# Turning the row sums to columns: fp32 matmuls replaced by fp32r ones over a cast and a remainder, in an eight-core graph attention kernel

## The chip, the cores and the metric

The kernel runs as one program on all 8 cores of one Trainium2 chip. Each core has TensorE (PE, the matmuls; PEld is its weight loads), VectorE (DVE), ScalarE (ACT), GpSimd (POOL) and SyncE (SP, which here only issues DMAs). The metric is the device time of the slowest core in microseconds (us); lower is better. Times shown are medians of several executions. The profile is that of one execution, on its slowest core, core 1.

## The reference

`x` is 3327 x 512, `adj` a sparse 0/1 matrix of 3327 x 3327 (both `adj_a` and `adj_b`).

```python
type_sum = adj @ x
attn_a = sigmoid(concat([type_sum, x], 1) @ Wa.T + ba)      # one number for each node
attn_b = sigmoid(concat([type_sum, x], 1) @ Wb.T + bb)
h = x @ W_sa
scores = (h @ a_sa[0, :512])[:, None] + (h @ a_sa[0, 512:])[None, :]
e = where(adj != 0, exp(-leaky_relu(scores, 0.01)), 0)
x_a = (e / (e.sum(1, keepdims=True) + 1e-5)) @ h
x_b = adj @ (x @ W_gcnb) + b_gcnb
out = layernorm(x + sigmoid(attn_a * x_a + attn_b * x_b))
```

## The kernel before

Each core computes 416 nodes of its own (`OWN`) against all nodes in 26 tiles of 128. The layout is transposed: the 512 features lie on partitions in four blocks (`KT`), a core's own nodes along the free dimension. Precision is kept by splitting each fp32 operand into an fp32r cast (`_hi`) and an fp32r remainder (`_lo`): ACT writes the cast, DVE subtracts it from the source, and PE multiplies hi x hi, hi x lo and lo x hi.

**Opening.** PE builds the vectors of the attention scores; `left` on DVE makes `l_col`, the left scores of the own nodes, on partitions in four columns of 104 (`CH`); these are spread over all partitions into `l_row` (L426).

**Main loop**, j from 0 to 25. PE adds tile j to `z1` = (e x) in four PSUM banks (L568 to L570, 12 matmuls) and tile j + 6 to `z2` = (adj x) in the other four (L536, 8 matmuls). ACT makes the exponentials and casts, DVE the masks, the remainders, the running sum `esum` and the right scores. The order on every engine is the order of the code; semaphores join the engines. SP and POOL issue the loads into rings.

**Turn to the output.** `sum_rows` (L582, L585, L586) makes five rows of 416 in `gate_bank`, the last bank of `z2`: for each own node the two gates' sums by the casts of the gate weights, the two by their remainders, and the sum of e (the denominator). ACT copies these rows to the tile `rows` (L457); a sixth row of `rows` is l, brought by a DMA from `l_row` (L286). `turn_rows` (L596) then turns them to columns, one plain fp32 matmul for each of the four output chunks (one of 32 nodes, three of 128): the stationary operand is `rows`, 6 partitions by 32 or 128 nodes, the moving one `fold`, 6x4, which adds the weights' cast and remainder row of each gate. The result is four columns a chunk: two gate sums, the denominator, and l. PE runs `project_low` on `z2` (L603 to L607, the products for the chunk of 32 nodes) ahead of the turn and `project_low` on `z1` (the same lines) behind it, and then `project` (L614 to L616) for chunk 1, 2 and 3, each with `z2` and then `z1`; the last `z1` product is in two halves.

DVE takes the `z1` remainders (L806), the L809 cast, four dots of the gates with x (L674), the gate sum (L820) and the gates (L823, L825). ACT adds `gates` = exp (L464) and `row_up` = exp of l, from PSUM (L465), which scales the 1e-5 of the denominator (L828). For each chunk DVE then mixes: `gated_p2` (L844, L847), `mix` (L856, L859), ACT's tanh (L476), `add_row` (L866), the statistics (L871 to L879) and the normalisation, and SP stores. `x_own` is loaded again with the own rows in the order of the output chunks (L294, seven DMAs by the table `RESIDUAL`), for the last steps and for the gate dots.

## Time and profile before

| what | us |
|---|---|
| median of 3 runs | 143.78 |
| lowest, highest | 143.53, 144.46 |
| the profiled execution | 143.68 |
| its span, first to last instruction | 141.9 |
| PE busy in it | 133.9 |
| DVE busy | 116.1 |
| ACT busy | 75.2 |
| POOL busy | 24.1 |

Busy times overlap between engines. The span is that of the slowest core; those of the eight cores lie between 140.8 and 141.9 us. The mean granted clock of TensorE on the cores was 0.985 to 0.997 of full speed. Matmuls are pipelined, so that a matmul's length (0.35 to 0.40) is more than the step from one to the next, which is what it costs; the same holds, less so, for DVE and ACT. A bracket at a row's end is idle time of the engine just before it and what ended that. All line numbers are those of the kernel before.

### The profile page before, as it was taken

What the parts mean: (1) busy time and instruction counts of PE and PEld (TensorE: products, weight loads), DVE (VectorE), ACT (ScalarE), POOL (GpSimd) and SP (SyncE); (2) the same over time, 40 slices, a digit from 0 to 9 for tenths busy, and PEclk for the clock granted to TensorE, in tenths of its full rate; (3) what the DMA queues carried; (4) which work ended last, traced back from release to release, by engine and by line L of the source; (5) the groups of instructions that cost most, each with busy time, mean ns of one, the idle gap of its engine ahead of it and who ended that gap; (6) DMA issues with size and microseconds to landing.
All of it is one profiled execution on the core that took longest, in us unless ns stands there. A gap on an engine that the chain in (4) does not pass through costs nothing.

```text
span 141.9 us, 2185 instructions; the slowest of 8 cores (140.8 to 141.9 us)
## 1 busy us (share of the span) xinstructions
PE 133.9 (94%) x692; PEld 124.4 (88%) x692; DVE 116.1 (82%) x254; ACT 75.2 (53%) x155; POOL 24.1 (17%) x64
## 2 busy tenths in 40 slices
PE   7989999999999999999999999999999999999920
PEld 7947989899999999999999999999999756888920
DVE  0734989999999898998999999998899197778772
ACT  3334645566666766556656565575450285912361
POOL 7960001112211111111000000000000000035580
PEclk9999999999999999999999999999999999999996
DMA  2899999895554546484815152610000000000014
GB/s 100 207 295 341 275 321 338 227 271 143 139 141 133 140 128 143 125 221 128 245 51 187 66 175 65 204 54 0 2 0 0 0 5 0 2 2 18 10 64 148
DMA packets 11407, 18.15 MB, mean 128 GB/s; under 512 B 1859, under 2 KB 5443, under 8 KB 11395
## 3 DMA queue, kind: packets, MB, share of 16 engines
q1 hardware_dynamic: 7363, 12.11, 29.6%
q0 software_dynamic: 3744, 5.54, 14.4%
q10 hardware_dynamic: 288, 0.36, 0.7%
q8 instruction: 5, 0.08, 0.2%
q14 instruction: 7, 0.06, 0.1%
HBM read 17.15 MB, written 0.85 MB: 127 GB/s over the span
## 4 chain that ended last, share of the span: by engine, by line
PE 83%; DMA 5%; DVE 5%; ACT 2%; issue 1%; SPq 1%; DVEq 0%; ACTq 0%
PE bank L536 20%; PE bank L568 13%; PE bank L570 13%; PE bank L569 13%; DMA q<-w_sa_t_dram 5%; PE bank L616 4%; PE bank L614 4%; PE bank L615 4%; PE bank L545 2%; PE bank L552 2%; PE bank L605 1%; PE bank L582 1%; PE bank L607 1%; ACT u L374 1%; DVE product L674 1%
## 5 line engine op out<-in xcount | busy, mean ns | idle before, releaser
L568 PE MATMUL bank<-e_hi,x_hi 128*128 128x416 f32 x104 | 36.6, 352 | 0.1
L570 PE MATMUL bank<-e_hi,x_lo 128*128 128x416 f32 x104 | 36.4, 350 | 0.0
L569 PE MATMUL bank<-e_lo,x_hi 128*128 128x416 f32 x104 | 36.4, 350 | 0.0
L386 ACT ACTIVATE e_hi<-u,c_col 128x416 fp32r<-128x416 f32 x26 | 16.7, 644 | 31.6 <-DVE u L709 28.1
L536 PE MATMUL bank<-adj,x_lo 128*128 128x416 f32 x80 | 28.1, 351 | 0.0
L536 PE MATMUL bank<-adj,x_hi 128*128 128x416 f32 x80 | 28.0, 350 | 0.0
L312 POOL DMA_DIRECT2D adj<-adj_t_dram x26 | 14.1, 561 | 50.0 <-DVE u L709 34.8
L568 PEld LDWEIGHTS bank<-e_hi,x_hi 128*128 128x128 f32 x104 | 19.5, 188 | 0.6 <-DVE e_lo L714 0.5
L569 PEld LDWEIGHTS bank<-e_lo,x_hi 128*128 128x128 f32 x104 | 19.5, 188 | 0.2
L570 PEld LDWEIGHTS bank<-e_hi,x_lo 128*128 128x128 f32 x104 | 19.5, 188 | 0.2
L680 DVE TENSOR_TENSOR x_lo<-stage,x_hi 128x512 fp32r<-128x512 f32 x22 | 15.2, 691 | 3.5 <-ACT x_hi L363 3.5
L374 ACT ACTIVATE u<-l_row,r_col 128x416 f32<-128x416 f32 x26 | 16.7, 643 | 1.6 <-DVE r_col L674 1.5
L714 DVE SCALAR_TENSOR_TENSOR e_lo<-u,c_col,e_hi 128x416 fp32r<-128x416 f32 x26 | 16.8, 646 | 0.6 <-ACT e_hi L386 0.5
L729 DVE SCALAR_TENSOR_TENSOR esum<-u,c_col,esum 128x416 f32<-128x416 f32 x26 | 16.8, 647 | 0.0
L709 DVE SCALAR_TENSOR_TENSOR u<-adj,u 128x416 f32<-128x416 f32 x26 | 15.2, 585 | 0.7 <-ACT u L374 0.6
L536 PEld LDWEIGHTS bank<-adj,x_lo 128*128 128x128 f32 x80 | 15.0, 188 | 0.1
L536 PEld LDWEIGHTS bank<-adj,x_hi 128*128 128x128 f32 x80 | 15.0, 188 | 0.1
L674 DVE CUSTOM_DVE_ANT_0 product<-stage,v_r 128x512 bf16<-128x512 f32 x22 | 15.0, 684 | 0.0
L348 POOL TENSOR_TENSOR moment<-moment,factor 128x1 f32<-128x1 f32 (+1 forms) x11 | 3.7, 335 | 62.4 <-DVE moment L879 61.8
L363 ACT CAST x_hi<-stage 128x512 fp32r<-128x512 f32 x22 | 13.3, 605 | 0.5 <-DMA stage<-x_dram 0.5
L495 PE MATMUL bank<-y 128*128 128x128 f32 x36 | 7.0, 370 | 1.0 <-DVE y L743 1.0
L495 PEld LDWEIGHTS bank<-y 128*128 128x128 f32 x36 | 6.8, 282 | 1.1 <-DVE y L743 1.0
(134 smaller groups left out, 184.1 us busy)
## 6 DMA issues: line engine op xcount, KB each, us to landing
stage<-x_dram SPq DMA_DIRECT2D x22, 256.0 KB, 3.1
adj<-adj_t_dram POOLq DMA_DIRECT2D x26, 208.0 KB, 6.6
x_own<-x_dram SPq DMA_DIRECT2D x4, 256.0 KB, 8.9
stage<-w_gcnb_dram SPq DMA_DIRECT2D x4, 256.0 KB, 3.9
stage<-w_sa_dram SPq DMA_DIRECT2D x4, 256.0 KB, 3.1
q<-w_sa_t_dram SPq DMA_DIRECT2D x3, 256.0 KB, 5.3
w_row<-w_gate_row_dram SPq DMA_DIRECT2D x2, 256.0 KB, 16.3
out_dram<-y SPq DMA_DIRECT2D x2, 256.0 KB, 2.1
```

The lines of the kernel that those rows point to most:

```text
L312: nc.gpsimd.dma_start(adj[:, j % ADJ_RING, :], adj_t[j]).then_inc(adj_loaded[j % ADJ_RING], 16)
L374: nc.scalar.activation(u[:, j % U_RING, :], l_row[:, :], ACT.Exp, bias=r_col[:, j:j + 1]) \
L386: nc.scalar.activation(e_hi[:, j % E_RING, :], u[:, j % U_RING, :], ACT.Copy, scale=c_col[:, j:j + 1]) \
L536: ins = nc.tensor.matmul(z2[k][:, 0:OWN], part[:, d], adj[:, j % ADJ_RING, :], start=(j == 0 and part is hi), stop=(j == LAST and part is lo))
L568: nc.tensor.matmul(z1[k][:, 0:OWN], hi[:, d], e_hi[:, s, :], start=(j == 0), stop=False)
L569: nc.tensor.matmul(z1[k][:, 0:OWN], hi[:, d], e_lo[:, s, :], start=False, stop=False)
L570: ins = nc.tensor.matmul(z1[k][:, 0:OWN], lo[:, d], e_hi[:, s, :], start=False, stop=(j == LAST))
L674: nc.vector.tensor_tensor_reduce(product[0:in0.shape[0], len(dots) % 2, :], in0, in1, 1.0, 0.0, ALU.mult, ALU.add, accum).then_inc(done, 1)
L680: nc.vector.tensor_tensor(lo, raw(n), hi.bitcast(F32), ALU.subtract).then_inc(lo_ready, 1)
L709: nc.vector.scalar_tensor_tensor(w, adj[:, j % ADJ_RING, :].bitcast(F32), 0.0, w, ALU.not_equal, ALU.min).then_inc(masked, 1)
L714: nc.vector.scalar_tensor_tensor(e_lo[:, j % E_RING, :], w, c, e_hi[:, j % E_RING, :].bitcast(F32), ALU.mult, ALU.subtract).then_inc(e_lo_ ...
L729: nc.vector.scalar_tensor_tensor(esum[:, :], w, c, esum[:, :], ALU.mult, ALU.add).then_inc(esum_steps, 1)
```

## The change

The tile `rows` becomes fp32r with the cast rows on partitions 0 to 4 (ACT, as before) and the remainder rows on partitions 32 to 36 (new, DVE, behind the L809 cast); the partitions between are zeroed once by POOL. `fold_w`, fp32r, has the fold matrix at 0 and again at 32, made by four small additions on DVE in the main loop at j = 6, where POOL made the two halves of `fold` in the opening. The turn's four matmuls have 64 partitions and fp32r operands. The sixth row, l, goes: seven small DMAs on SP, in front of the seven of `x_own`, lay `l_col` out by output chunk in `l_own`, and ACT makes `row_up` from it after the main loop, in front of its copy of `esum`. The turn waits for `rows_lo_ready` where it waited for `l_moved`.

```diff
--- before.py
+++ after.py
@@ -41,6 +41,7 @@
 WARM = 12
 FILL = 3
 ROWS = 5
+FOLD = 32
 
 
 def own_layout(nodes):
@@ -130,8 +131,9 @@
         gate_w = sb("gate_w", [P, KT, ROWS], F32R)
         den_col = sb("den_col", [P, ROWS])
         den_w = sb("den_w", [P, ROWS], F32R)
-        rows = sb("rows", [P, OWN])
-        fold = sb("fold", [P, 4])
+        rows = sb("rows", [P, OWN], F32R)
+        fold_w = sb("fold_w", [P, 4], F32R)
+        l_own = sb("l_own", [P, CHUNKS])
         gate_x = sb("gate_x", [P, CHUNKS, 2])
         gate_sum = sb("gate_sum", [P, CHUNKS, 2])
         gates = sb("gates", [P, CHUNKS, 2])
@@ -160,7 +162,7 @@
         gate_bank = z2[CHUNKS - 1]
         sums_flat = gate_bank[:, OWN:OWN + 4 * CHUNKS]
         row_sums = sums_flat.rearrange("p (c g) -> p c g", c=CHUNKS)
-        gate_ps, den_ps, l_ps = row_sums[:, :, 0:2], row_sums[:, :, 2], row_sums[:, :, 3]
+        gate_ps, den_ps = row_sums[:, :, 0:2], row_sums[:, :, 2]
 
 
         own_loaded = [sem(f"own_loaded{c}") for c in range(CHUNKS)]
@@ -182,8 +184,9 @@
         exp_done, masked, esum_steps, e_hi_ready, e_lo_ready, z1_steps, z2_steps = (
             sem(n) for n in ("exp_done", "masked", "esum_steps", "e_hi_ready", "e_lo_ready", "z1_steps", "z2_steps"))
 
-        gate_x_ready, fold_ready, rows_summed, rows_ready = (
-            sem(n) for n in ("gate_x_ready", "fold_ready", "rows_summed", "rows_ready"))
+        gate_x_ready, fold_w_ready, rows_zero, rows_summed, rows_hi_ready, rows_lo_ready, l_own_zero = (
+            sem(n) for n in ("gate_x_ready", "fold_w_ready", "rows_zero", "rows_summed", "rows_hi_ready",
+                             "rows_lo_ready", "l_own_zero"))
         den_col_ready, esum_hi_ready, esum_lo_ready = (
             sem(n) for n in ("den_col_ready", "esum_hi_ready", "esum_lo_ready"))
         gate_hi_ready, gate_lo_ready, x_dots, raised, columns_summed, gate_adds, gate_exp, gate_den, gates_ready = (
@@ -282,14 +285,16 @@
                 sp.dma_start(gate_bias[:, g:g + 1], b_gate[g].to_broadcast([P, 1])).then_inc(vectors_loaded, 16)
             sp.dma_start(bias_row[:, :], b_gcnb.to_broadcast([P, D])).then_inc(vectors_loaded, 16)
             sp.dma_start(gate_col[:, :, :], w_gate_col).then_inc(vectors_loaded, 16)
-            sp.wait_ge(l_row_ready, 1)
-            sp.dma_start(rows[ROWS:ROWS + 1, :], l_row[ROWS:ROWS + 1, :]).then_inc(l_moved, 16)
             for n in range(CHUNKS + STAGES, len(PIECES)):
                 load(n)
             sp.wait_ge(hi_ready, CHUNKS)
             sp.wait_ge(lo_ready, CHUNKS)
             sp.wait_ge(l_dots, CHUNKS)
             sp.wait_ge(r_dots, CHUNKS)
+            sp.wait_ge(l_own_zero, 1)
+            for c, row, first, among, count in RESIDUAL:
+                sp.dma_start(l_own[row:row + count, c:c + 1], l_col[among:among + count, first:first + 1]) \
+                    .then_inc(l_moved, 16)
             for c, row, first, among, count in RESIDUAL:
                 sp.dma_start(x_res[row:row + count, c, :], x[first, among:among + count, :]).then_inc(res_loaded, 16)
             for c in range(CHUNKS - 1):
@@ -317,10 +322,8 @@
             nc.gpsimd.affine_select(out=ident[:, :], in_=ident[:, :], compare_op=ALU.not_equal, fill=1.0, base=0,
                                     pattern=[[-1, P]], channel_multiplier=1).then_inc(ident_ready, 1)
             pool.wait_ge(ident_ready, 1)
-            nc.gpsimd.tensor_tensor(fold[0:ROWS + 1, 0:2], ident[0:ROWS + 1, 0:2], ident[0:ROWS + 1, 2:4], ALU.add) \
-                .then_inc(fold_ready, 1)
-            nc.gpsimd.tensor_tensor(fold[0:ROWS + 1, 2:4], ident[0:ROWS + 1, 4:6], ident[0:ROWS + 1, 6:8], ALU.add) \
-                .then_inc(fold_ready, 1)
+            nc.gpsimd.memset(l_own[:, :], 0.0).then_inc(l_own_zero, 1)
+            nc.gpsimd.memset(rows[0:2 * FOLD, :].bitcast(F32), 0.0).then_inc(rows_zero, 1)
             nc.gpsimd.memset(den_col[:, 0:ROWS - 1], 0.0).then_inc(den_col_ready, 1)
             nc.gpsimd.memset(den_col[:, ROWS - 1:ROWS], 1.0).then_inc(den_col_ready, 1)
             nc.gpsimd.memset(esum[:, :], 0.0).then_inc(consts_ready, 1)
@@ -446,6 +449,8 @@
                     take_z2(j - TAKE_Z2)
 
 
+            act.wait_ge(l_moved, 16 * len(RESIDUAL))
+            nc.scalar.activation(row_up[:, :], l_own[:, :], ACT.Exp, scale=-SLOPE / STEEP).then_inc(row_up_ready, 1)
             act.wait_ge(esum_steps, TILES)
             act.wait_ge(z1_steps, TILES - E_RING + 1)
             nc.scalar.copy(e_hi[:, TILES % E_RING, :], esum[:, :]).then_inc(esum_hi_ready, 1)
@@ -454,7 +459,8 @@
             for k in range(KT):
                 nc.scalar.copy(z1_hi[:, k, 0:OWN], z1[k][:, 0:OWN]).then_inc(z1_hi_ready, 1)
             act.wait_ge(rows_summed, 1)
-            nc.scalar.copy(rows[0:ROWS, :], gate_bank[0:ROWS, 0:OWN]).then_inc(rows_ready, 1)
+            act.wait_ge(rows_zero, 1)
+            nc.scalar.copy(rows[0:ROWS, :], gate_bank[0:ROWS, 0:OWN]).then_inc(rows_hi_ready, 1)
             for c in range(EARLY_DOTS // 2):
                 raise_own(c)
             act.wait_ge(p2_done, 1)
@@ -462,7 +468,6 @@
             nc.scalar.copy(shifted[0][0:LOW, :], z2[0][LOW:2 * LOW, :]).then_inc(p2_shifted, 1)
             act.wait_ge(gate_adds, 1)
             nc.scalar.activation(gates[:, :, :], gate_sum[:, :, :], ACT.Exp, scale=-1.0).then_inc(gate_exp, 1)
-            nc.scalar.activation(row_up[:, :], l_ps, ACT.Exp, scale=-SLOPE / STEEP).then_inc(row_up_ready, 1)
             gated_bias(0)
             act.wait_ge(p1_done, 1)
             nc.scalar.copy(shifted[1][0:LOW, :], z1[0][LOW:2 * LOW, :]).then_inc(p1_shifted, 1)
@@ -588,13 +593,13 @@
 
             def turn_rows():
 
-                pe.wait_ge(rows_ready, 1)
-                pe.wait_ge(fold_ready, 2)
-                pe.wait_ge(l_moved, 16)
+                pe.wait_ge(rows_hi_ready, 1)
+                pe.wait_ge(rows_lo_ready, 1)
+                pe.wait_ge(fold_w_ready, 4)
                 pe.wait_ge(sums_zero, 1)
                 for c in range(CHUNKS):
-                    ins = nc.tensor.matmul(row_sums[0:COUNT[c], c, :], rows[0:ROWS + 1, ROW0[c]:ROW0[c] + COUNT[c]],
-                                           fold[0:ROWS + 1, :], start=True, stop=True)
+                    ins = nc.tensor.matmul(row_sums[0:COUNT[c], c, :], rows[0:2 * FOLD, ROW0[c]:ROW0[c] + COUNT[c]],
+                                           fold_w[0:2 * FOLD, :], start=True, stop=True)
                 ins.then_inc(columns_summed, 1)
 
             def project_low(into, hi, h, done):
@@ -788,6 +793,11 @@
                 for n in range(split_until(j - 1), split_until(j)):
                     split_lo(n)
                 if j == FIRST_GATE:
+                    for r in (0, FOLD):
+                        for g in range(2):
+                            here = r + 4 * g
+                            nc.vector.tensor_tensor(fold_w[r:r + FOLD, 2 * g:2 * g + 2], ident[r:r + FOLD, here:here + 2],
+                                                    ident[r:r + FOLD, here + 2:here + 4], ALU.add).then_inc(fold_w_ready, 1)
                     dve.wait_ge(vectors_loaded, 16 * 6)
                     dve.wait_ge(gate_hi_ready, 1)
                     nc.vector.tensor_tensor(gate_w[:, :, 2:4], gate_col[:, :, :], gate_w[:, :, 0:2].bitcast(F32),
@@ -808,6 +818,9 @@
             dve.wait_ge(z1_lo_ready, KT)
             nc.vector.tensor_copy(z1_hi[:, :, OWN:OWN + LOW], z1_lo[:, :, OWN - LOW:OWN].bitcast(F32)) \
                 .then_inc(z1_low_ready, 1)
+            dve.wait_ge(rows_hi_ready, 1)
+            nc.vector.tensor_tensor(rows[FOLD:FOLD + ROWS, :], gate_bank[0:ROWS, 0:OWN], rows[0:ROWS, :].bitcast(F32),
+                                    ALU.subtract).then_inc(rows_lo_ready, 1)
             for n in range(EARLY_DOTS, 2 * CHUNKS):
                 gate_dot(n)
             dve.wait_ge(x_dots, 2 * CHUNKS)
```

On PE, at the turn, two `project_low` calls around it. Before:

```order
L607 MATMUL bank<-w_hi,z_hi 64x512
L596 MATMUL bank<-fold,rows 32x4 [waits l_moved,sums_zero,fold_ready,rows_ready]
L596 MATMUL bank<-fold,rows 128x4 x3
L603 MATMUL bank<-w_hi,x_hi 64x512 [waits z1_low_ready,z1_lo_ready]
L605 MATMUL bank<-w_lo,x_hi 32x512 x2
```

and after the change:

```order
L612 MATMUL bank<-w_hi,z_hi 64x512
L601 MATMUL bank<-fold_w,rows 32x4 [waits fold_w_ready,sums_zero,rows_lo_ready,rows_hi_ready]
L601 MATMUL bank<-fold_w,rows 128x4 x3
L608 MATMUL bank<-w_hi,x_hi 64x512 [waits z1_low_ready,z1_lo_ready]
L610 MATMUL bank<-w_lo,x_hi 32x512 x2
```

The place and the number of matmul instructions stay; the operands and one of the waits differ.

On DVE, from the `z1` remainders to the first of the last four gate dots. Before:

```order
L806 TENSOR_TENSOR x_lo<-bank,x_hi 128x416 [waits z1_hi_ready] x4
L809 CAST x_hi<-x_lo 128x4x32 [waits z1_lo_ready]
L674 ISA product,gate_x<-x_own,w_row 128x512 [waits x_dots]
L674 ISA gate_x 128x1
```

and after the change:

```order
L816 TENSOR_TENSOR x_lo<-bank,x_hi 128x416 [waits z1_hi_ready] x4
L819 CAST x_hi<-x_lo 128x4x32 [waits z1_lo_ready]
L822 TENSOR_TENSOR rows<-bank,rows 5x416 [waits rows_hi_ready]
L679 ISA product,gate_x<-x_own,w_row 128x512 [waits x_dots]
L679 ISA gate_x 128x1
```

One instruction stands between, and the dots and all behind them come after it.

On ACT, from the last two `z2` copies (L391) to the rows copy. Before:

```order
L391 CAST z_hi<-bank 128x416 [waits z2_steps] x2
L451 CAST e_hi<-esum 128x416 [waits z1_steps,esum_steps]
L455 CAST x_hi<-bank 128x416 [waits z1_steps]
```

and after the change:

```order
L394 CAST z_hi<-bank 128x416 [waits z2_steps] x2
L453 ACTIVATE row_up<-l_own 128x4 [waits l_moved]
L456 CAST e_hi<-esum 128x416 [waits z1_steps,esum_steps]
L460 CAST x_hi<-bank 128x416 [waits z1_steps]
```

The `row_up` exponential has moved from behind the gates' one to here, with a wait for the seven DMAs.

## Rows read from the trace of the kernel before

**Rows 1.** page: the span, first line of the profile

```profile
span 141.9 us, 2185 instructions; the slowest of 8 cores (140.8 to 141.9 us)
```

**Rows 2.** chain of work that ended last, in order of time: start, length, what

```profile
132.73 0.23 PE bank L616
135.86 0.49 DVE y L859
```

**Rows 3.** timeline of PE, start, length, engine, line, operation, out<-in

```profile
114.22 0.39 PE L603 MATMUL bank<-w_hi,z_hi 128*64 128x512 f32 x1
114.45 0.62 PE L605 MATMUL bank<-w_lo,z_hi 128*32 128x512 f32 x2
...
115.84 0.40 PE L607 MATMUL bank<-w_hi,z_hi 128*64 128x512 f32 x1
...
117.07 0.45 PE L603 MATMUL bank<-w_hi,x_hi 128*64 128x512 f32 x1
117.36 0.63 PE L605 MATMUL bank<-w_lo,x_hi 128*32 128x512 f32 x2
```

**Rows 4.** timeline of PE's weight loads around the turn; [idle before <-releaser]

```profile
116.17 0.89 PEld L596 LDWEIGHTS bank<-fold,rows 6*32 6x32 f32 x8 [0.42 <-issue]
...
116.32 0.29 PEld L596 LDWEIGHTS bank<-fold,rows 6*128 6x128 f32 x2
...
116.87 0.19 PEld L596 LDWEIGHTS bank<-fold,rows 6*128 6x128 f32 x1
```

**Rows 5.** timeline of PE's weight loads, the other fp32 matmul, in the opening

```profile
18.34 0.36 PEld L525 LDWEIGHTS bank<-y,ones 128*128 128x128 f32 x2
```

**Rows 6.** timeline of DVE, from the end of the sums to the last mix

```profile
113.09 2.08 DVE L806 TENSOR_TENSOR x_lo<-bank,x_hi 128x416 fp32r<-128x416 f32 x4 [3.43 <-ACT x_hi L455]
115.21 0.23 DVE L809 CAST x_hi<-x_lo 128x128 fp32r<-128x128 f32 x1
115.35 0.69 DVE L674 CUSTOM_DVE_ANT_0 product<-x_own,w_row 128x512 bf16<-128x512 f32 x1
...
119.99 0.74 DVE L844 SCALAR_TENSOR_TENSOR q<-stage,gates,q 32x512 f32<-32x512 f32 x1 [0.52 <-ACT q L401]
...
130.22 0.75 DVE L859 SCALAR_TENSOR_TENSOR y<-bank,alpha,q 128x512 f32<-128x512 f32 x1 [0.30 <-PE bank L616]
...
134.43 0.48 DVE L859 SCALAR_TENSOR_TENSOR y<-bank,alpha,q 128x256 f32<-128x256 f32 x1 [0.41 <-PE bank L616]
```

**Rows 7.** timeline of ACT, the two copies beside the new activation and rows

```profile
105.82 0.54 ACT L451 CAST e_hi<-esum 128x416 fp32r<-128x416 f32 x1 [0.26 <-PE bank L570]
...
114.42 0.50 ACT L457 COPY rows<-bank 5x416 f32<-5x416 f32 x1
```

**Rows 8.** timeline of DVE, steady loop, at FIRST_GATE

```profile
47.08 0.16 DVE L793 TENSOR_TENSOR gate_w<-gate_col,gate_w 128x8 fp32r<-128x8 f32 x1
47.16 0.58 DVE L709 SCALAR_TENSOR_TENSOR u<-adj,u 128x416 f32<-128x416 f32 x1
47.66 0.69 DVE L674 CUSTOM_DVE_ANT_0 product<-stage,v_r 128x512 bf16<-128x512 f32 x1
...
48.83 0.65 DVE L714 SCALAR_TENSOR_TENSOR e_lo<-u,c_col,e_hi 128x416 fp32r<-128x416 f32 x1
```

**Rows 9.** timeline of PE, the steady loop, start of tile 8's attention sum

```profile
53.56 0.35 PE L568 MATMUL bank<-e_hi,x_hi 128*128 128x416 f32 x1
```

**Rows 10.** SP's DMA issues L294; landings of L272; a window behind, last column GB/s

```profile
L294 SPq DMA_DIRECT2D x_own<-x_dram x7: 306/401/1164, 87.3 to 91.1; - x7
...
DMA to landing us min/median/max: 2.5/3.5/18.7
...
94.00:96.00 2.00, 2.00 (x13) 2.00 (x12) 2.00 (x6) 1.35 (x3) 0.00 (x0) 1.00 0.00 0
```

**Rows 11.** timeline of POOL, the opening

```profile
1.69 0.18 POOL L320 TENSOR_TENSOR fold<-ident 6x2 f32<-6x2 f32 x1
...
2.04 0.43 POOL L326 MEMSET esum<- 128x416 f32 x1
```

## The prediction

> **What bounds the kernel now.** I read the span first [rows 1], then the chain of waits in order of time, then the timelines of the tail. The profiled execution took 143.68 us around a span of 141.9 us, so 1.8 us lie outside the span. The chain is TensorE almost without a break until the last weight product; the reader is to see in [rows 2] that it leaves PE at the L616 of 132.73, and that the next piece is VectorE's second half mix at 135.86. From there a fixed tail of mix, tanh, statistics, normalisation and store follows, which the change does not touch. So a saving on PE ahead of 132.73 counts only if VectorE can take the results as much earlier.
>
> The place of the change is the turn, L596, between two `project_low` calls. [Rows 3] show the normal step there: L603 to the next matmul is 0.23 us (114.22 to 114.45). The last L607 starts at 115.84, so the next 512-column matmul was due at 116.07. Instead L603 starts at 117.07 and its follower at 117.36. The turn costs 117.36 - 116.07 - 0.23 = 1.06 us. [Rows 4] split it: the weight loads stand idle for 0.42 us and begin at 116.17, eight of them run until the last starts at 116.87, and the load of L603 comes only 0.20 us later, at 117.07. The releaser is "issue": none of the turn's four waits is late. The rows copy ended at 114.92 [rows 7].
>
> **TensorE's part.** Before, each of the four fp32 matmuls runs as two passes, eight loads. After, fp32r takes one pass, four loads: one of 32 columns and three of 128. From [rows 4] the two 32-column loads take 116.32 - 116.17 = 0.15, so 0.075 apiece; the six 128-column ones start between 116.32 and 116.87, five steps, 0.11 apiece. Half of them go: 0.075 + 3 x 0.11 = 0.405 us off the turn, if the two gaps stay. L603 then starts near 116.67.
>
> Do the gaps stay? They are not those of fp32: the other fp32 matmul, L525 with 128 rows, loads at 18.34 directly behind fp32r work with no idle time marked [rows 5]. What is special at the turn is its 6 of 128 partitions; the new one uses 64 of 128, again a part. I take it that both gaps stay. If they went, the turn's first load still could not begin before the remainder is there (115.97 at the earliest, below), and L603's would follow 0.405 later, at 116.38: 0.69 us earlier than now. The lower end is nothing gained.
> The Trainium skill, page "TensorEngine Tiling (Array Packing)", section "Key Properties", says that a change of the tiling mode, not just of the tile, drains TensorE. By that rule 64 rows drain at both ends as 6 do, and PE's term is 0.405; without it, 0.69. The trace agrees for rows of the array, but in [rows 3] 64- and 32-column products follow each other at 0.23 us with no drain, so for columns it shows none.
>
> **The added wait.** The turn now waits for VectorE's remainder, 5x416 from PSUM. It stands behind the L809 cast, which ends at 115.44; the next instruction starts at 115.35 now [rows 6]. The casts and subtractions with 416 columns take 0.58 to 0.65 [rows 8]; the closest, L806, takes 2.08 for four. So it ends between 115.93 and 116.09, and the engine that waits knows it some 0.04 us later (L806 ends at 115.17, and L809, which waits for it, starts at 115.21). The first copy, which it needs, is there since 114.92. PE asks at 116.17 [rows 4]: a cover of 0.04 to 0.20, and no stall. Behind this wait stand the turn itself, then L603 and every product of the tail.
>
> **VectorE's part.** The remainder is in front of the last four gate dots. Its step is 0.50 us (47.16 to 47.66 for 416 columns [rows 8]); it could be as much as its full 0.65, or, if five partitions were cheap, down to a small instruction's 0.16, that of L793. Rows of 32 and of 128 partitions have the same durations in this kernel (0.74 and 0.75, [rows 6]), so I take 0.50. It cannot be below nothing, because the instruction is added. All after it moves by 0.50: the dots, the gate sum, the gates' exponential on ACT, the gated bias, and the q of 119.99. The 0.52 of idle time marked there is no reserve, since ACT's bias waits for the gates that VectorE makes. ACT loses the row_up exponential there, but VectorE had other work during it, so that brings nothing.
> The reserve is further on: VectorE waits 0.30 us for PE at 130.22 and 0.41 at 134.43, the first half mix [rows 6]. Between these the chain goes over tanh and back and keeps its length. So VectorE moves later by 0.50 - 0.30 = 0.20 after the first, and is ready 0.41 - 0.20 = 0.21 before the 134.43 of now. PE would be ready 0.405 before it. The later one decides: the mix starts 0.21 us earlier, and the second mix at 135.86 (which follows the first by 1.43 on VectorE as on PE) and the end as well. Half of PE's gain is given back.
>
> **What else moves.** Four additions of 32x2 stand in the loop ahead of L793: at 0.16 each 0.64 us at the most, at L793's step of 0.08 (47.08 to 47.16) 0.32. They delay e_lo of tile 8, written from 48.83, ready 49.48 [rows 8], which PE takes at 53.56 [rows 9]: 4.1 us of cover; nothing on the path. POOL drops two additions of 0.18 and gains two memsets, of which the 64x416 one costs what 128x416 costs, 0.43 [rows 11]: all adj loads are issued about 0.1 us later, which can shift the crowded opening by that much either way; I put nothing down.
> SP drops one issue and gains seven in front of the seven of x_own. At the 0.31 to 1.16 us of L294 [rows 10] that is 2.1 to 8.1 us, from 87.3. The DMA engines moved nothing from 94 on [rows 10], so x_own lands by 94 + 8.1 = 102.1 at the latest by these rows, and the first early gate dot runs at 106.6. l_own is issued by 91.4 to 95.4 and lands 3.5 later in the median, under 99. On ACT its new wait stands in front of the esum copy of 105.82, and the exponential fits in the 0.26 us that ACT idles there [rows 7]. Queued behind it are the esum copy, the z1 copies and the rows copy.
>
> **Sum.** 143.68 - 0.21 = 143.47 us for the profiled execution. It lies 0.10 under the median of the runs shown, 143.78; against that the forecast is 143.57, 143.6 us. The unknown terms: VectorE's step at 0.16 gives the full 0.405 (143.4), at 0.65 only 0.06 (143.7); PE's gain at 0.69 changes nothing while VectorE decides.
>
> **The rivals.** (a) *TensorE's gain counts in full*, because the new instruction slips in more cheaply than 0.30. For it: only five partitions. Against: the equal rows of 32 and 128 partitions. 143.78 - 0.405 = 143.4.
> (b) *Nothing is left*: the remainder comes after 116.17 and PE waits as long as it gained, or the four fp32r passes are no quicker than eight. For it: the cover may be 0.04 only. Against: it would have to be 0.4 late. 143.8.
> (c) *Slower: l_own comes late and stops ACT.* 416 pieces of 4 bytes are a kind of transfer that this trace does not have, and the longest landing of L272 was 18.7 us [rows 10]. Issued by 95.4, it would land at 114.1; the row_up exponential (some 0.2), esum copy (0.54) and its remainder (0.57) would let PE go on at 115.5, where it now does at 113.85: 1.65 us, 145.4 us. It decides from a landing at 112.5 on. Against: that landing was in the crowded opening, and here the queue is empty.
>
> **Chances.** The forecast (0.1 to 0.3 us gained) 0.60, (a) 0.13, (b) 0.23, (c) 0.04. The first three lie within 1% of before, which is about what a measurement of this kernel tells from no change; (c) is 1.1% above. Faster by over 1% would need 1.4 us, more than the whole turn costs; I leave it 0.01 for what I don't see, slower 0.04, within 1% 0.95. The range is (a) to (b) with the spread of the three runs (143.53 to 144.46) and 0.1 for the opening around them: 143.1 to 144.3.
>
> **What would show it.** In the profile after: four loads at the turn in about 0.4 us with a gap of 0.4 before and 0.2 behind; L603 0.4 earlier relative to the L607 before it; the remainder ending before the turn's first load; no idle time of VectorE before the mix of chunk 2, and before the half mix of chunk 3 only on PE's side nothing left, so that the chain leaves PE earlier and goes over VectorE; ACT without a wait for DMA near 105. Wrong it would be if PE waits for the remainder, if VectorE still waits for PE at both mixes, or if ACT waits for l_own.

## The result, and the profile after

The changed kernel takes 143.86 us (median of 20 runs, 143.34 to 144.57) where the kernel before took 143.52 in as many runs beside it (142.93 to 144.46). The ratio is 1.0028, with a 95% interval of 1.0014 to 1.0041: 0.40 us slower, where 0.21 us were forecast as a gain. The profiled execution took 143.85 us around a span of 142.1 us (before 141.9 [rows 1]), on core 2.

The chain of waits now leaves TensorE at the last product of the main loop, ahead of the row sums, goes over ScalarE's copy of `z1`, VectorE's last `z1` remainders, its gate dots, ScalarE's gated bias and VectorE's mixes, and does not come back (before, it was on TensorE until 132.73 [rows 2]). Start, length, what:

```profile
111.95 0.20 PE bank L575
112.18 0.52 ACT x_hi L460
112.72 2.10 DVE x_lo L816 x4
115.71 0.69 DVE product L679
...
119.44 0.73 ACT q L404
120.72 0.75 DVE q L857
```

TensorE at the turn, PE timeline and then the weight loads (start, length, engine, line, operation, out<-in):

```profile
115.47 0.40 PE L612 MATMUL bank<-w_hi,z_hi 128*64 128x512 f32 x1
115.80 0.52 PE L601 MATMUL bank<-fold_w,rows 64*32 64x4 f32 x4
116.25 0.45 PE L608 MATMUL bank<-w_hi,x_hi 128*64 128x512 f32 x1
116.54 0.62 PE L610 MATMUL bank<-w_lo,x_hi 128*32 128x512 f32 x2
```

```profile
115.80 0.44 PEld L601 LDWEIGHTS bank<-fold_w,rows 64*32 64x32 f32 x4 [0.41 <-issue]
116.25 0.13 PEld L608 LDWEIGHTS bank<-w_hi,x_hi 128*64 128x64 f32 x1
```

By the measure of the prediction the turn costs 116.54 - (115.47 + 0.23) - 0.23 = 0.61 us, against 1.06 [rows 3]: 0.45 gained. The idle time of the loads ahead of it is 0.41, against 0.42 [rows 4], and the 0.20 behind them stayed as well; all of the gain lies between the first load and the last, 0.25 us apart where they were 0.70. VectorE's rows, from the remainders to the last mix:

```profile
112.72 2.08 DVE L816 TENSOR_TENSOR x_lo<-bank,x_hi 128x416 fp32r<-128x416 f32 x4 [3.43 <-ACT x_hi L460]
114.84 0.23 DVE L819 CAST x_hi<-x_lo 128x128 fp32r<-128x128 f32 x1
115.09 0.58 DVE L822 TENSOR_TENSOR rows<-bank,rows 5x416 fp32r<-5x416 f32 x1
115.71 0.69 DVE L679 CUSTOM_DVE_ANT_0 product<-x_own,w_row 128x512 bf16<-128x512 f32 x1
...
120.72 0.74 DVE L857 SCALAR_TENSOR_TENSOR q<-stage,gates,q 32x512 f32<-32x512 f32 x1 [0.89 <-ACT q L404]
...
130.54 0.75 DVE L872 SCALAR_TENSOR_TENSOR y<-bank,alpha,q 128x512 f32<-128x512 f32 x1
...
134.26 0.48 DVE L872 SCALAR_TENSOR_TENSOR y<-bank,alpha,q 128x256 f32<-128x256 f32 x1
```

Three things are to be seen against [rows 6]. From the cast to the first dot it takes 115.71 - 114.84 = 0.87 us, where it took 0.14: the new instruction costs 0.73, not 0.50. The idle time ahead of q (L857, L844 before) is 0.89 instead of 0.52. And there is no idle time left at the mix of chunk 2 (0.30 before) nor at the half mix of chunk 3 (0.41 before).

The end of the kernel, in timelines: before, POOL (chunk 2's normalisation) and SP (the last two stores); then the same after.

```profile
136.24 2.08 POOL L352 TENSOR_SCALAR y<-y,moment 128x512 f32<-128x512 f32 x1
...
138.35 0.35 SPq L300 DMA_DIRECT2D out_dram<-y  x1
139.42 0.33 SPq L302 DMA_DIRECT2D out_dram<-y  x1
```

```profile
136.62 2.29 POOL L355 TENSOR_SCALAR y<-y,moment 128x512 f32<-128x512 f32 x1
...
138.94 0.35 SPq L305 DMA_DIRECT2D out_dram<-y  x1
139.34 0.43 SPq L307 DMA_DIRECT2D out_dram<-y  x1
```

The store of chunk 2 was issued 1.07 us ahead of the last one and is now 0.40 ahead. The last store takes longer to land; from the list of DMA issues (KB, median us from issue to landing), before and after:

```profile
out_dram<-y SPq DMA_DIRECT2D x1, 160.0 KB, 1.8
```

```profile
out_dram<-y SPq DMA_DIRECT2D x1, 160.0 KB, 2.3
```

The row sums start at 111.2 us in one profiled execution and at 112.3 in another (medians of the eight cores), further apart than what is looked for. So the following table, worked out from the traces, counts from the first five-column product of the row sums on each core, and has the median of the eight cores of one execution. Cores on which nothing else waits agree within 0.08 us in the first four columns (most within 0.03) and within 0.2 in the last.

```
us behind the first        q of     half mix  issue of       issue of    end of
product of the row sums    chunk 0  chunk 3   chunk 2 store  last store  the span
before                      7.65     22.08     26.01          27.08       29.60
after                       8.74     22.28     26.96          27.35       30.19
before_pad5                 8.01     22.08     26.00          27.08       29.61
after_pad2                  8.38     21.91     26.59          26.98       29.78
after_pad2_small3           8.37     21.91     26.59          26.95       29.33
after_no_rem                7.65     21.63     25.55          26.63       29.11
after_rem_same              8.13     21.67     26.37          26.76       29.58
after_rem_128               8.15     21.68     26.38          26.77       29.64
before_late3                7.65     22.08     27.17          27.56       30.43
l_only                      7.64     22.08     26.00          27.08       29.56
before_early8               6.78     22.08     26.00          27.08       29.56
after_early8                7.16     21.63     25.55          26.63       29.11
after_early8_k128           7.14     21.47     25.39          26.47       29.01
after_early8_remfirst       7.15     21.63     25.55          26.62       29.15
after_early8_both           7.13     21.40     25.33          26.40       28.87
```

q is the one of the 32-node chunk (L844 before). q comes 1.09 us later, the half mix 0.20, chunk 2's store 0.95, the end 0.59. Between the half mix and the end there are 7.91 us where there were 7.52: 0.39 us are lost in what the prediction called a fixed tail. The 0.95 of chunk 2's store are 0.68 at chunk 2's mix, 0.05 up to GpSimd's normalisation, and 0.22 in it, since it takes 2.29 to 2.30 instead of 2.08 us on every core. That length stands in the changed kernel, in `after_pad2`, `after_pad2_small3` and `after_pad2_pool3`, and as 2.32 in the two `after_rem` runs. In the changed kernel VectorE's `add_row` (L879), which reads two tiles, starts 0.09 us ahead of it, and in `after_rem_same` 0.02 behind; in the kernel before, `after_early8` and `before_late3` nothing of that kind starts so close, and it takes 2.08. That the one lengthens the other is likely, not shown.

### The profile page after: what moved, and what is told of

It reads as the page before. It is cut to its first block, busy times and chain, and to the rows that moved or that the text cites. A ratio compares the mean times of both kernels' runs of the same rounds, so it can differ in the third digit from the quotient of the medians.

```text
span 142.1 us, 2189 instructions; the slowest of 8 cores (140.6 to 142.1 us)
## 1 busy us (share of the span) xinstructions
PE 132.8 (93%) x688; PEld 123.1 (87%) x688; DVE 116.9 (82%) x259; ACT 75.2 (53%) x155; POOL 24.3 (17%) x64
## 4 chain that ended last, share of the span: by engine, by line
PE 67%; DVE 16%; ACT 5%; DMA 5%; issue 4%; SPq 1%; DVEq 0%; ACTq 0%
PE bank L541 20%; PE bank L573 13%; PE bank L575 13%; PE bank L574 13%; DMA q<-w_sa_t_dram 5%; DVE product L679 3%; DVE y L872 2%; PE bank L550 2%; DVE q L860 2%; ACT y L481 2%; PE bank L557 2%; DVE x_lo L816 1%; DVE stats L884 1%; ACT u L377 1%; DVE y L879 1%
## 5 line engine op out<-in xcount | busy, mean ns | idle before, releaser
L500 PE MATMUL bank<-y 128*128 128x128 f32 x36 | 6.2, 338 | 1.0 <-DVE y L748 1.0
L500 PEld LDWEIGHTS bank<-y 128*128 128x128 f32 x36 | 6.0, 251 | 1.1 <-DVE y L748 1.0
```

## The experiments

**A count of instructions.** ScalarE's bias follows the gates as before: it starts 0.24 us behind the start of L838 (119.44 and 119.20), as it did behind L825 (119.07 and 118.83). And yet q starts 1.28 us behind the bias's start, where it was 0.92. ScalarE's row and VectorE's in the changed kernel:

```profile
119.44 0.72 ACT L404 ACTIVATE q<-bias_row,gates 32x512 f32<-32x512 f32 x1 [0.48 <-DVE gates L838]
```

```profile
119.20 0.20 DVE L838 RECIPROCAL gates<-gates 128x8 f32<-128x8 f32 x1
```

The edits are one-column memsets on VectorE at j = 6 that nothing waits for.

```diff
+        spare = sb("spare", [P, 8])
...
+                    for n in range(5):
+                        nc.vector.memset(spare[:, n:n + 1], 0.0)
```

`before_pad5`, on the kernel before:

> The kernel before with five one-column memsets on VectorE (nothing waits for them) in the main loop at j = 6. Theory F (VectorE loses some 0.4 us each time its instructions reach a fixed point of its stream, and a change of the number of instructions moves that point): the loss, hidden before behind the wait for tanh, now falls on q of chunk 1 (L844 before), whose idle time of 0.52 us grows by 0.3 to 0.4; the end moves later by less than that, 0 to 0.3 us. Rival (the longer idle time ahead of q in the changed kernel comes of ScalarE or of the memory that both use): the five memsets leave q's idle time at 0.5 to 0.55, and the time within 0.1 us of before.

`after_pad2`, the changed kernel with two:

> The changed kernel with two one-column memsets on VectorE in the main loop at j = 6. Theory F: the fixed point of the stream falls one instruction before q, where VectorE waits for ScalarE anyway; the idle time ahead of q falls from 0.89 to about 0.5, the gated y of chunk 2 and its store are issued some 0.3 us earlier, and the time falls by 0.1 to 0.4 us against the changed kernel. Rival: idle time ahead of q stays near 0.89, the time stays at about 0.4 us above before.

The row of q in `before_pad5`, then in `after_pad2`:

```profile
122.14 0.74 DVE L847 SCALAR_TENSOR_TENSOR q<-stage,gates,q 32x512 f32<-32x512 f32 x1 [0.89 <-ACT q L402]
```

```profile
121.25 0.74 DVE L860 SCALAR_TENSOR_TENSOR q<-stage,gates,q 32x512 f32<-32x512 f32 x1 [0.53 <-ACT q L405]
```

The stall comes with five more instructions in the old kernel and goes with two more in the new one. It belongs to neither kernel's data flow but to where an instruction stands in VectorE's stream; the change adds five instructions ahead of q, as many as `before_pad5`. Times: `before_pad5` 1.0003 of before (0.9974 to 1.0031), since the reserves at the mixes take it up; `after_pad2` 1.0001 (0.9986 to 1.0016), 0.41 us less at the end of the span than the changed kernel. What the stall is physically no run shows. The traces have one more sign: a transfer of 8192 bytes on an instruction queue (q14) begins 2.70 us behind the start of q in the kernel before, 0.67 behind it in `before_pad5` and in the changed kernel, and 0.25 in `after_pad2` (medians of eight cores), so it moves with the number of VectorE's instructions. Instruction fetching would do this: the Trainium skill, page "Runtime: NRT & Kernel Launch", section "Instruction fetch mechanics", says that an engine's instructions are streamed in blocks over a DMA queue of its own and that this is mostly hidden. Here, if that is what it is, it is not hidden behind a wait of 0.53 us.

**The remainder left out.** `after_no_rem`:

```diff
-                pe.wait_ge(rows_lo_ready, 1)
...
-            dve.wait_ge(rows_hi_ready, 1)
-            nc.vector.tensor_tensor(rows[FOLD:FOLD + ROWS, :], gate_bank[0:ROWS, 0:OWN], rows[0:ROWS, :].bitcast(F32),
-                                    ALU.subtract).then_inc(rows_lo_ready, 1)
```

> Leaves out the remainder rows (partitions 32 to 36 stay zero), so that the gates and the denominator are those of the cast rows alone; three memsets in the loop keep the place of VectorE's stream. Theory of the forecast (VectorE's instruction is what gives TensorE's gain back): step from the L809 cast to the first dot back to 0.14 us, everything of VectorE after it some 0.7 us earlier than in the changed kernel, q at or before its time of before, and the whole kernel 0.3 to 0.45 us faster than before. Rival (the loss is at the end, in stores and POOL, whatever VectorE does): within 0.1 us of the changed kernel, 0.3 above before.

0.9975 of before (0.9958 to 0.9993), end of the span 0.49 us earlier than before and 1.08 earlier than in the changed kernel. The whole gain of TensorE arrives when VectorE is not touched, with q at 7.65 as before. TensorE's first load of the turn starts 3.82 us behind the first product with or without the wait for the remainder, so the added wait never held it.

**What makes the remainder cost 0.73.** Both on `after_pad2`; the result goes to a tile that nothing reads. There is one execution of each (143.81 and 143.90 us, before 143.65 beside them), so that only their rows are read.

```diff
-            nc.vector.tensor_tensor(rows[FOLD:FOLD + ROWS, :], gate_bank[0:ROWS, 0:OWN], rows[0:ROWS, :].bitcast(F32),
+            nc.vector.tensor_tensor(rem[0:ROWS, :], gate_bank[0:ROWS, 0:OWN], rows[0:ROWS, :].bitcast(F32),
```

`after_rem_same` writes `rem[0:5]`, `after_rem_128` all of `rem`.

> after_pad2 with VectorE's remainder written to partitions 0 to 4 of a tile that nothing reads; rows 32 to 36 stay zero, so the remainder part of the row sums is left out. It reads, computes and waits as before the edit, but input and output stand on the same partitions. Theory S (it runs alone because its output is 32 partitions away from its inputs): it starts 0.14 behind the start of the L809 cast of before and the first dot follows 0.50 later, so that cast to dot takes 0.64 instead of 0.87. Theory P (it runs alone because it has only five partitions, or whatever follows a fp32 read of PSUM of this kind): cast to dot stays at 0.87.

> The same with all 128 partitions read and written (the 123 rows below hold nothing of use); the remainder part is again left out. Theory S: 0.64 from the cast to the first dot, as in the run with five. Theory P: this one 0.64, the one with five 0.87. If both stay at 0.87, it is neither the shift nor the number of partitions, but the reading of what ScalarE has just written, or the wait itself.

VectorE in `after_rem_same`:

```profile
115.18 0.23 DVE L823 CAST x_hi<-x_lo 128x128 fp32r<-128x128 f32 x1
115.33 0.57 DVE L826 TENSOR_TENSOR rem<-bank,rows 5x416 fp32r<-5x416 f32 x1
115.83 0.67 DVE L681 CUSTOM_DVE_ANT_0 product<-x_own,w_row 128x512 bf16<-128x512 f32 x1
```

and in `after_rem_128`:

```profile
115.32 0.23 DVE L823 CAST x_hi<-x_lo 128x128 fp32r<-128x128 f32 x1
115.46 0.58 DVE L826 TENSOR_TENSOR rem<-bank,rows 128x416 fp32r<-128x416 f32 x1
115.96 0.68 DVE L681 CUSTOM_DVE_ANT_0 product<-x_own,w_row 128x512 bf16<-128x512 f32 x1
```

Cast to dot is 0.65 and 0.64: the instruction overlaps both neighbours and costs its 0.50, with 5 partitions as with 128. Writing at partition 32 is what costs the other 0.23: it starts only when the cast has ended (0.25 instead of 0.15 behind its start), and the dot only when it has ended (0.62 instead of 0.50). The expectation's theory S put this to the distance between what the instruction reads and what it writes. The changed kernel's trace speaks for another reading, the distance from what the instruction before it wrote. The four additions that make `fold_w` each read and write the same partitions, from 0 twice and then from 32 twice; their rows, with the `gate_w` subtraction (from 0) behind them:

```profile
46.72 0.47 DVE L799 TENSOR_TENSOR fold_w<-ident 32x2 fp32r<-32x2 f32 x4
47.22 0.17 DVE L803 TENSOR_TENSOR gate_w<-gate_col,gate_w 128x8 fp32r<-128x8 f32 x1
```

In the trace the second starts 0.07 us behind the first and the fourth 0.08 behind the third, but the third 0.17 behind the second and `gate_w` 0.17 behind the fourth: 0.10 more at each change of partitions, without any distance between input and output. (The inputs of the additions change with their outputs; the remainder's inputs start at partition 0 as the cast's do, and only its output changes.) The Trainium skill states this rule on the page "VectorE: DVE Perf Modes", section "Two Vector instructions with no wait between them": an instruction whose output starts in another group of 32 partitions than the last output into the same memory starts only when all earlier ones have finished. By that rule both the remainder (rows 32 to 36) and the dot behind it (back to row 0) are held, and the traces agree, at 0.11 and 0.12 us.

`after_early8_remfirst` (below) puts the remainder ahead of the cast:

> after_early8 with VectorE's remainder rows ahead of the cast of the low columns instead of behind it. Theory of the forecast (step 0.50 us, as between other 416-column instructions): the step from the fourth z1 remainder to the rows remainder 0.50, from it to the cast 0.50 to 0.55. Rival (it runs alone wherever it stands, because its operands are on other partitions or because it is short of the form of its neighbours): 0.25 idle before it or 0.62 behind it again. TensorE's products with the cast columns, at 4.6 us behind the row sums, must not wait; time within 0.1 us of after_early8, and no core waits for the remainder at the turn.

```profile
112.79 2.08 DVE L816 TENSOR_TENSOR x_lo<-bank,x_hi 128x416 fp32r<-128x416 f32 x4 [0.94 <-ACT x_hi L460]
114.91 0.58 DVE L819 TENSOR_TENSOR rows<-bank,rows 5x416 fp32r<-5x416 f32 x1
115.52 0.23 DVE L822 CAST x_hi<-x_lo 128x128 fp32r<-128x128 f32 x1
```

It runs alone there too: it starts when the fourth `z1` remainder has ended (114.87) and the cast 0.61 later. The expectation's first case (0.50) failed. 0.9924 of before (0.9897 to 0.9951).

**The end of the kernel.** `before_late3` delays only chunk 2's normalisation in the kernel before:

```diff
-                for n, (dst, in0, in1, op) in enumerate(steps if c < CHUNKS - 2 else steps[:6]):
+                if c == CHUNKS - 2:
+                    steps += [(m[:, 9:10], m[:, 8:9], m[:, 8:9], ALU.mult), (m[:, 9:10], m[:, 9:10], m[:, 8:9], ALU.mult)]
+                for n, (dst, in0, in1, op) in enumerate(steps):
...
-            pool.wait_ge(moments[c], 8)
+            pool.wait_ge(moments[c], 12)
```

> The kernel before with four more GpSimd steps (together about 1.1 us) between the statistics of chunk 2 and its normalisation, on columns that nothing reads. VectorE, ScalarE and TensorE are untouched. Theory T3 (chunk 2's store, made 0.95 us later by the change, meets the last store on SyncE's queue and the DMA engines): the issue of chunk 2's store stands within 0.4 us of the last one, the last store lands 0.2 to 0.5 us later, and the kernel is 0.3 to 0.5 us slower than before. Rival (only the last chunk's own chain sets the end): within 0.1 us of before.

1.0063 of before (1.0042 to 1.0085), the end 0.83 us later, with TensorE and both mixes where they were. It is more than expected, and the rows show why:

```profile
138.99 0.75 DVE L896 TENSOR_SCALAR y<-y,moment 128x320 f32<-128x320 f32 x1
```

```profile
139.58 0.35 SPq L300 DMA_DIRECT2D out_dram<-y  x1
139.98 0.43 SPq L302 DMA_DIRECT2D out_dram<-y  x1
```

The 0.83 are three terms. VectorE's last normalisation takes 0.75 us instead of 0.45 while GpSimd's, which has ended by then in the kernel before, runs beside it: +0.27 in the last data ready. SyncE issues the last store only when it is through with chunk 2's, 0.24 behind its data instead of 0.03: +0.21. From issue to the end it takes 2.87 us instead of 2.52: +0.35. The second and third are what the changed kernel has (+0.21 and +0.32), the first it escapes.

`after_pad2_small3` keeps the issue and takes the bytes away; the other 112 rows of chunk 2 are left out of the output:

```diff
+                part = COUNT[c] if c < CHUNKS - 2 else 16
+                sp.dma_start(out_rows[ROW0[c]:ROW0[c] + part, :], y[0:part, c, :]).then_inc(stored, 16)
```

> after_pad2 with chunk 2's store cut to 16 of its 128 rows (the other rows of that chunk are left out of the output); it is still issued by SyncE when the chunk is ready. Theory (the bytes of chunk 2's store are in the way of the last store): the last store is issued no later than in after_pad2 and lands 0.25 to 0.35 us sooner behind its issue, 2.5 instead of 2.8, and the time falls by 0.2 to 0.35 us under after_pad2. If SyncE's issue is the larger share, the issue moves 0.2 earlier and the landing behind it keeps 2.8. Rival (the end is longer for a reason of its own): the same as after_pad2 in both.

0.9962 of before (0.9940 to 0.9985). The last store is issued 0.03 earlier than in `after_pad2` and the end comes 2.38 us behind the issue instead of 2.80: 0.42 us belong to the bytes of chunk 2's store in flight. The issue still waits for SyncE.

`after_pad2_pool3` gives chunk 2's store to GpSimd's queue:

> after_pad2 with chunk 2's store issued by GpSimd right behind its own normalisation, so that SyncE's queue is free for the last one. If the end lost its time to SyncE's queue, the last store is issued 0.2 us earlier and lands 0.2 to 0.5 earlier, and the time falls under that of after_pad2 by as much. If it lost it to the DMA engines, which have to move 256 KB of chunk 2 beside the last 128 KB or more, the last landing stays within 0.1 us of after_pad2 or later; GpSimd's issue of such a DMA may itself come up to 1 us later than SyncE's, which would make the kernel slower by up to that.

1.0209 of before (1.0174 to 1.0244). The last store is indeed issued 0.21 earlier (26.77 in the measure of the table), but GpSimd's own store is issued late, for 0.64 us, and lands after it, 2.8 us behind its issue:

```profile
138.99 0.64 POOL L358 DMA_DIRECT2D out_dram<-y  x1 [0.30 <-POOL y L356]
```

and in the list of DMA issues:

```profile
out_dram<-y POOLq DMA_DIRECT2D x1, 256.0 KB, 2.8
```

So this run shows what SyncE's queue costs, 0.21 us at the issue, and is no way out; where the rest of its 2.5 us at the end goes was not looked into.

**The l part alone.** `l_only` has the seven DMAs and `row_up` on the kernel before, with the fp32 turn on five partitions:

```diff
+            for c, row, first, among, count in RESIDUAL:
+                sp.dma_start(l_own[row:row + count, c:c + 1], l_col[among:among + count, first:first + 1]) \
+                    .then_inc(l_moved, 16)
...
+            act.wait_ge(l_moved, 16 * len(RESIDUAL))
+            nc.scalar.activation(row_up[:, :], l_own[:, :], ACT.Exp, scale=-SLOPE / STEEP).then_inc(row_up_ready, 1)
             act.wait_ge(esum_steps, TILES)
...
-            nc.scalar.activation(row_up[:, :], l_ps, ACT.Exp, scale=-SLOPE / STEEP).then_inc(row_up_ready, 1)
```

> The kernel before with the part of the change on l alone: seven small DMAs from l_col, row_up on ScalarE before the esum copy, no sixth row and no DMA out of l_row; the turn stays fp32, 5 partitions instead of 6, and VectorE has no new instruction. The forecast's term for it is nothing: the same time as before within 0.1 us, no idle time of ScalarE for a DMA near 105, q and the mixes where they are before. Rival (the small DMAs or the moved exponential carry part of the 0.4 us): 0.2 to 0.4 us slower, with ScalarE's esum copy or x_own later.

1.0000 of before (0.9983 to 1.0017), every column of the table within 0.04 of before. ScalarE in it, without a wait for a DMA:

```profile
105.55 0.21 ACT L454 ACTIVATE row_up<-l_own 128x4 f32<-128x4 f32 x1
105.85 0.54 ACT L457 CAST e_hi<-esum 128x416 fp32r<-128x416 f32 x1
```

**Keeping VectorE off the path.** One number in each kernel: the last four dots go into VectorE's idle time of 3.4 us ahead of the `z1` remainders.

```diff
-    EARLY_DOTS = 4
+    EARLY_DOTS = 8
```

> The kernel before with all eight gate dots ahead of the esum remainder, in VectorE's idle time before the z1 remainders (3.4 us, the four dots take 2.44). TensorE is then the only bound up to both mixes. Theory: q comes about 2 us earlier but the half mix of chunk 3 stays where it is (TensorE), chunk 2's normalisation comes some 0.1 us earlier or not at all; time within 0.15 us of before. Rival (VectorE before q is on the path even before the change): 0.3 us or more faster.

> The changed kernel with the same move of the four dots. Theory: VectorE's remainder and the longer idle time ahead of q are both off the path, TensorE's 0.45 us counts in full: half mix of chunk 3 0.45 earlier than before relative to the row sums, chunk 2's store about 1 us ahead of the last one again, and the time 0.35 to 0.5 us under before and before_early8, 0.8 under the changed kernel. Rival (the stores at the end or the small DMAs are the loss): the time stays within 0.15 us of the changed kernel.

Before gains nothing, 1.0003 (0.9985 to 1.0022), and the changed kernel becomes faster than both: 0.9960 of before (0.9938 to 0.9983). Its end comes 0.45 us earlier than in `before_early8`, which is TensorE's 0.45, although q still has 0.90 us of idle time ahead of it. Chunk 2's store is 1.08 ahead of the last one again, and the last one ends 2.48 behind its issue.

**The gaps around the turn.** `after_early8_k128` and, with the remainder ahead of the cast as in `after_early8_remfirst`, `after_early8_both`:

```diff
-            nc.gpsimd.memset(rows[0:2 * FOLD, :].bitcast(F32), 0.0).then_inc(rows_zero, 1)
+            nc.gpsimd.memset(rows[:, :].bitcast(F32), 0.0).then_inc(rows_zero, 1)
+            nc.gpsimd.memset(fold_w[:, :].bitcast(F32), 0.0).then_inc(fold_w_ready, 1)
...
-                    ins = nc.tensor.matmul(row_sums[0:COUNT[c], c, :], rows[0:2 * FOLD, ROW0[c]:ROW0[c] + COUNT[c]],
-                                           fold_w[0:2 * FOLD, :], start=True, stop=True)
+                    ins = nc.tensor.matmul(row_sums[0:COUNT[c], c, :], rows[0:P, ROW0[c]:ROW0[c] + COUNT[c]],
+                                           fold_w[0:P, :], start=True, stop=True)
```

> after_early8 with the turn over all 128 partitions (rows 64 to 127 zero on both sides). The forecast took it that the 0.42 us ahead of the turn and the 0.20 behind it come of the turn using a part of the 128 partitions. Then both shrink: the weight load directly behind the last product of the 64-column kind, held only by VectorE's remainder (idle 0.1 to 0.35 instead of 0.41), and nothing behind: 0.2 to 0.35 us faster than after_early8. Rival (the gaps belong to the short matmuls, or to the four semaphores waited for, not to the partitions): both stay at 0.41 and 0.2, no difference.

> Both of the last two edits on after_early8. If the 128 partitions take the gaps away, the remainder is now ready before the turn asks: idle time of the weight loads ahead of the turn under 0.1, and the time 0.4 to 0.6 us under after_early8, 1.0 under before. Rival as in after_early8_k128: no difference from after_early8.

TensorE at the turn in `after_early8_both`, on core 0, and its weight loads:

```profile
115.03 0.40 PE L613 MATMUL bank<-w_hi,z_hi 128*64 128x512 f32 x1
115.27 0.50 PE L602 MATMUL bank<-fold_w,rows 128*32 128x4 f32 x4
115.63 0.42 PE L609 MATMUL bank<-w_hi,x_hi 128*64 128x512 f32 x1
115.89 0.62 PE L611 MATMUL bank<-w_lo,x_hi 128*32 128x512 f32 x2
```

```profile
114.81 0.13 PEld L613 LDWEIGHTS bank<-w_hi,z_hi 128*64 128x64 f32 x1
115.04 0.64 PEld L602 LDWEIGHTS bank<-fold_w,rows 128*32 128x32 f32 x4
```

The idle time ahead of the turn is gone: its first load starts beside the last product, as any other does. The turn costs 115.89 - 115.26 - 0.23 = 0.40 us instead of 0.61. The Trainium skill's rule that a change of the tiling mode drains TensorE (page "TensorEngine Tiling (Array Packing)", section "Key Properties"), weighed in the prediction, is borne out for the rows of the array: two changes fewer, 0.21 us less. With `after_early8_k128` alone it is 0.46 on the cores where nothing else waits: the remainder then comes too late by the rest. Against `after_early8` the half mix comes 0.16 and 0.23 us earlier; the expectations had 0.2 to 0.35 and 0.4 to 0.6 for the time. Times: 0.9923 (0.9895 to 0.9950) and 0.9917 (0.9887 to 0.9947), with `after_early8_remfirst` at 0.9924; the intervals lie over each other, so that the order of these three rests on the table alone, where `after_early8_both` ends 0.24 us ahead of `after_early8`. It is the fastest version that was run: 142.70 us against 143.92 for before, run beside it. Only 0.73 us of that stand in the table. The rest is open, and little of it may be the kernel's: `after_early8_remfirst` is within 0.04 us of `after_early8` in every column and yet has 0.9924 where `after_early8` has 0.9960. The kernel before took 143.92 beside the one and 143.64 beside the other. One weakness of it is also seen: in each of the profiles of `after_early8`, `after_early8_k128` and `after_early8_both` one core of eight has TensorE waiting there for VectorE, which came late out of the main loop and has lost its cushion of idle time.

## Why the prediction was wrong, step by step

The forecast of 0.21 us gained failed at two steps: VectorE's term, 0.50 predicted and 1.09 measured at q, of which its reserves took 0.89; and the tail behind the half mix, put down as fixed, which grew by 0.39.

*What bounds the kernel.* Right about TensorE until the last product. Wrong in "a fixed tail of mix, tanh, statistics, normalisation and store follows, which the change does not touch". The tail holds a second chain, chunk 2's statistics, GpSimd's normalisation and SyncE's store, which hangs on VectorE from the mix of chunk 2 on. It was 1.07 us ahead of the last store. Made 0.95 later, it costs 0.53 us: 0.21 at SyncE's queue and 0.32 in flight. That is more than the whole of TensorE's gain.

*TensorE's part.* Predicted 0.405, measured 0.45: the prediction took 0.075 for the load of 32 columns that stays, but from it to the next load it is 0.03. The gaps stayed, and the reason given (a part of the 128 partitions) held where it could be tested: over 128 partitions the turn costs 0.40, 0.66 less than before, where the prediction had 0.69 for it.

*The added wait.* No stall, as predicted; the remainder ended at 115.67 and the first load began at 115.80.

*VectorE's part.* This is the term that failed first: 0.50 predicted, with 0.65 as the upper bound, 0.73 measured. The step of equal neighbours is right for the instruction itself (0.50 in `after_rem_same`); 0.23 come of its output at partition 32, between neighbours that write from partition 0. The bound was too low as well, for it counted the instruction's own duration, not the overlap that its neighbours lose. On top of it stand 0.36 us at q that no step had, since they come of the number of instructions.

*The reserves.* Predicted 0.30 + 0.41 = 0.71; they were worth 0.90: q 1.09 later makes the half mix 0.20 later, q 0.73 later 0.17 earlier, q 0.48 later 0.41 earlier, which is 0.89 to 0.90 each time. A bracket counts from the end of the instruction before, while the next starts up to 0.1 us before that end when it waits for nothing: in the changed kernel the 0.30 at chunk 2's mix were worth 0.41 and the 0.41 at the half mix 0.48. So with the 0.50 as predicted nearly all of TensorE's gain would have reached the mix, not 0.21.

*Still no gain then.* `after_rem_same`, in its one execution, is that case: remainder at 0.50, no stall at q, half mix 0.41 earlier. Its end is at 29.58, that of before (29.60): the last store's two terms take all of it. The forecast of a gain would have failed with every term of VectorE right.

*The sum.* At the half mix: 1.09 - 0.90 = +0.19 (0.20 measured). From there to the last data ready -0.14, mainly because the second half mix no longer waits for TensorE (1.31 behind the first instead of 1.44). Issue +0.21, in flight +0.32. Together 0.58, and the end of the span is 0.59 later; the ratio of the times gives 0.40 us, with an interval from 0.20 to 0.59 (the medians themselves differ by 0.34).

*What was hidden.* The l DMAs and `row_up` cost nothing (`l_only`), as predicted. The four additions and the memset of `rows` had no run of their own; the additions took 0.50 us of VectorE at j = 6, within the 0.32 to 0.64 that the prediction gave them, and `after_no_rem`, which has both, is faster than before. Rival (c) did not happen: the seven DMAs were issued from 87.4 to 92.7 and ScalarE waited for none. (The prediction's range for the last issue, 91.4 to 95.4, should begin at 87.3 + 2.1 = 89.4; nothing hangs on it.) Rival (b), "nothing is left", has nearly the right time (143.8) by a wrong mechanism: TensorE gained what it should. The time measured, 143.86, lies in the range; its sign is against the forecast.

## What to carry to other kernels

Before an instruction is put on an engine that "has reserve", follow everything that hangs on that engine to the end of the kernel, the helper's chain and its store too, and note how far each store stands ahead of the last one. Small work that writes to other partitions than its neighbours is priced by both neighbours' overlap as well; better, put it, or the work behind it, into idle time that lies before the critical stretch. And when a cost appears at an instruction whose inputs are on time, change the number of instructions ahead of it before looking for a cause in the data flow.

## What the runs showed of the hardware

- VectorE loses some 0.36 us at one instruction, at a place set by how many instructions stand ahead of it: five more bring it out in the kernel before, two more hide it in the changed one.
- A 5x416 subtraction on VectorE costs 0.50 us between neighbours, as one of 128x416 does, and 0.73 when it writes at partition 32 and its neighbours from partition 0; a 32x2 addition starts 0.17 instead of 0.07 us behind the one before when it writes from partition 32 and that one from 0.
- A 160 KB store lands 1.8 us behind its issue with chunk 2's 256 KB store issued 1.07 us ahead of it, and 2.3 us with that store 0.40 us ahead (each on the slowest core).
- VectorE's normalisation of 128x320 takes 0.75 instead of 0.45 us when it starts 1.5 us into GpSimd's of 128x512 (`before_late3`). GpSimd's takes 2.08 us there and in the kernel before, and 2.30 in the changed kernel, where VectorE starts an instruction on two tiles 0.09 us ahead of it.
- Four short products over 64 of the 128 partitions cost TensorE 0.61 us between full ones, over all 128 0.40.
